# Sources of VectorE's two-tensor steps, and the place of the norm's root, in a two-layer attention kernel

## What was changed

Steps of VectorE that read two SBUF tensors are gone. The low half of q and k is taken from the PSUM bank, with the bias added, in one operation; a head's output is multiplied in place in its PSUM bank, ScalarE copies the high half from there and VectorE subtracts it from the bank; one DMA per quarter moves both halves. The low half of xn is computed by GpSimd. The root, twelve steps on VectorE from a bit-pattern seed with three Newton steps, becomes six on GpSimd: a power and one Newton step. GpSimd adds four chunks of head 3 instead of six in the passes but the last; TensorE sums the others. Steps are placed anew in the tables, and the DMA scratch is set to 4096.

```diff
-SUMS = 6
+SUMS = [6, 6, 6, 4, 6, 6, 6, 6]
-    0: ((4, 0), (4, 0), (4, 1, 1), (4, 1, 1)),
+    0: ((4, 0), (4, 0), (4, 1, 1), (4, 2, 0)),
...
-ROOT_AT = [(3, 2, 0), (3, 2, 0), (3, 2, 0), (3, 2, 0), (3, 2, 0), (3, 2, 0), (3, 2, 1), (3, 2, 1),
-           (3, 2, 1), (3, 3, 0), (3, 3, 0), (3, 3, 0)]
+ROOT_BEFORE = (3, 1)
-NORMED_AT = [((3, 5, 1), (3, 6, 0), (3, 6, 1)), ((3, 5, 1), (3, 6, 1), (4, 0, 0)),
-             ((3, 7, 1), (4, 0, 0), (4, 1, 1)), ((3, 7, 1), (4, 0, 1), (4, 1, 1))]
+NORMED_AT = [((3, 3, 0), (3, 3, 1)), ((3, 4, 0), (3, 4, 1)),
+             ((3, 5, 0), (3, 5, 1)), ((3, 6, 0), (3, 6, 1))]
+LOW_AFTER = [(3, 3), (3, 4), (4, 1), (4, 1)]
+HIGH_OUT_AT, LOW_OUT_AT = (5, 1), (6, 1)
@@ gpsimd
+            def root(i):
+                before = POOL_GN_STEPS * i
+                pool.wait_ge(gn_step, GN_STEPS * (i + 1))
+                nc.gpsimd.tensor_tensor(g_root[:, :], g_var[:, :], g_power[:, :], ALU.pow).then_inc(gn_root, 1)
+                pool.wait_ge(gn_root, before + 1)
+                nc.gpsimd.tensor_tensor(g_t1[:, :], g_root[:, :], g_root[:, :], ALU.mult).then_inc(gn_root, 1)
...
+            def low_norm(i, n):
+                pool.wait_ge(xn_whole, 4 * i + n + 1)
+                pool.wait_ge(xn_high, 4 * (i - 1) + n + 1)
+                nc.gpsimd.tensor_tensor(xn_lo[:, t, cols], whole_norm(t, u), xn_hi[:, t, cols].bitcast(F32),
+                                        ALU.subtract).then_inc(xn_split, 1)
@@ gpsimd, body
                     for a in range(1, sums_of(h, last) + 1):
+                        if (h, a) == ROOT_BEFORE and not last:
+                            root(i + 1)
...
+                            for k in [k for k, at in enumerate(LOW_AFTER) if at == (h, a)]:
+                                low_norm(i + 1, k)
@@ scalar
-                    act.wait_ge(gn_step, GN_STEPS * (i + 1))
+                    act.wait_ge(gn_root, POOL_GN_STEPS * (i + 1))
+            def head_out_high(i, h):
+                act.wait_ge(product_done, HEADS * i + h + 1)
+                wait(act, attn_in[h % 2], 64 * (4 * i + h // 2))
+                nc.scalar.copy(head_out[:, h % 2, 0, :], acc[h % 2][:, 0:TQ]).then_inc(head_high, 1)
@@ vector
-                nc.vector.tensor_tensor(head_out[:, h % 2, :], acc[h % 2][:, 0:TQ], rden[:, :],
-                                        ALU.mult).then_inc(head_done, 1)
+                nc.vector.tensor_tensor(acc[h % 2][:, 0:TQ], acc[h % 2][:, 0:TQ], rden[:, :],
+                                        ALU.mult).then_inc(product_done, 1)
+            def head_out_low(i, h):
+                dve.wait_ge(head_high, HEADS * i + h + 1)
+                nc.vector.tensor_tensor(head_out[:, h % 2, 1, :], acc[h % 2][:, 0:TQ], head_out[:, h % 2, 0, :].bitcast(F32),
+                                        ALU.subtract).then_inc(head_done, 1)
-                nc.vector.tensor_tensor(qk[:, tile, cols], qk[:, tile, cols], qk_hi[:, tile, cols].bitcast(F32),
-                                        ALU.subtract).then_inc(split_done, 1)
+                nc.vector.scalar_tensor_tensor(qk[:, tile, cols], proj_bank(k, prologue)[:, :], proj_bias(tile, layer),
+                                               qk_hi[:, tile, cols].bitcast(F32), ALU.add, ALU.subtract).then_inc(split_done, 1)
@@ tensor
                 if kinds[-1] == "qk":
-                    return qk_evac, 16 * i + 2 * kinds.count("qk")
+                    return split_done, 8 * i + kinds.count("qk")
```

More of the change, by code:

```diff
@@ L51 @@
 GROUP = C // 32
-SEED_FLIP, SEED_SCALE = 0x7FFFFFFF, 0.6785 * 2.0 ** -65
 LOADS = 6
-GN_STEPS = 23
+GN_STEPS = 12
+POOL_GN_STEPS = 6
 PROJ = 12
@@ L209, in attention_blocks @@
         const_set = sem("const_set")
+        power_set = sem("power_set")
         gn_step = sem("gn_step")
+        gn_root = sem("gn_root")
         gn_mean_mm = sem("gn_mean_mm")
@@ L223, in attention_blocks @@
         w_split = sem("w_split")
-        attn_high = sem("attn_high")
-        attn_split = sem("attn_split")
+        product_done = sem("product_done")
+        head_high = sem("head_high")
+        last_high = sem("last_high")
+        last_low = sem("last_low")
         slot_in = [sem(f"slot_in{s}") for s in range(SLOTS)]
@@ L261, in attention_blocks, with last_rows, last_product @@
         LAST_TILE, LAST_ROWS = head_rows(HEADS - 1)
-        ROWS_BEFORE = slice(0, LAST_ROWS.start)
-        def whole_last(u):
-            return psums[LAST_ROWS, 0, HALF * u:HALF * u + HALF]
+        def last_rows(part, j):
+            return attn[LAST_ROWS, part, LAST_TILE, TQ * j:TQ * j + TQ]
+        def last_product(j):
+            return acc[(HEADS - 1) % 2][D * j:D * j + D, 0:TQ]
         def last_bank(k):
@@ L295, in sums_before, with proj_bias @@
         def sums_before(i, h, last):
-            if last:
-                return SUMS * HEADS * i + sum(LAST_SUMS[:h])
-            return SUMS * (HEADS * i + h)
+            return sum(SUMS) * i + sum((LAST_SUMS if last else SUMS)[:h])
         def sums_of(h, last):
-            return LAST_SUMS[h] if last else SUMS
+            return LAST_SUMS[h] if last else SUMS[h]
+        def proj_bias(tile, layer):
+            b = {0: 0, 1: 2, 2: 1}.get(tile)
+            return b_late[:, :] if b is None else bs[:, layer, b:b + 1]
         def proj_bank(k, prologue):
@@ L336, in load @@
                 counts = [(score_mm, UNITS * (HEADS * i + h - SLOTS + 1)),
-                          *((qk_evac, 16 * i + 2 * half) for half in halves), *((split_done, 8 * i + half) for half in halves)]
+                          *((qk_evac, 8 * i + half) for half in halves), *((split_done, 8 * i + half) for half in halves)]
                 counts = [(s, v if isinstance(v, int) else sp.to_reg(v)) for s, v in counts]
@@ L370, in regroup @@
                 for j in range(QUARTERS):
-                    sp.dma_start(attn[rows, t, TQ * j:TQ * j + TQ].bitcast(F32),
-                                 head_out[D * j:D * j + D, h % 2, :]).then_inc(attn_in[h % 2], 16)
+                    sp.dma_start(attn[rows, :, t, TQ * j:TQ * j + TQ].bitcast(F32),
+                                 head_out[D * j:D * j + D, h % 2, :, :].bitcast(F32)).then_inc(attn_in[h % 2], 16)
             def take_values(i, j):
@@ L437, in _, with low_weights @@
         def _(pool):
+            def root(i):
[4 more added lines that the diff above has]
+                nc.gpsimd.tensor_tensor(g_t1[:, :], g_root[:, :], g_root[:, :], ALU.mult).then_inc(gn_root, 1)
+                pool.wait_ge(gn_root, before + 2)
+                nc.gpsimd.tensor_tensor(g_t2[:, :], g_t1[:, :], g_half[:, :], ALU.mult).then_inc(gn_root, 1)
+                pool.wait_ge(gn_root, before + 3)
+                nc.gpsimd.tensor_tensor(g_t3[:, :], g_t2[:, :], g_offset[:, :], ALU.add).then_inc(gn_root, 1)
+                pool.wait_ge(gn_root, before + 4)
+                nc.gpsimd.tensor_tensor(rstd[:, :], g_root[:, :], g_t3[:, :], ALU.mult).then_inc(gn_root, 1)
+                pool.wait_ge(gn_root, before + 5)
+                nc.gpsimd.tensor_tensor(shift_gn[:, :], g_mean[:, :], rstd[:, :], ALU.mult).then_inc(gn_root, 1)
+            def low_weights(layer):
+                for t in range(CT):
+                    pool.wait_ge(w_high, CT * layer + t + 1)
+                    nc.gpsimd.tensor_tensor(ws_lo[:, layer, t, :], whole_weights(layer, t),
+                                            ws_hi[:, layer, t, :].bitcast(F32), ALU.subtract).then_inc(w_split, 1)
+            def low_norm(i, n):
+                t, u = NORMED[n]
+                cols = slice(HALF * u, HALF * u + HALF)
+                pool.wait_ge(xn_whole, 4 * i + n + 1)
+                pool.wait_ge(xn_high, 4 * (i - 1) + n + 1)
+                nc.gpsimd.tensor_tensor(xn_lo[:, t, cols], whole_norm(t, u), xn_hi[:, t, cols].bitcast(F32),
+                                        ALU.subtract).then_inc(xn_split, 1)
             def body(i, last):
@@ L449, in body @@
                                                 ALU.add).then_inc(sum_done, 1)
+                        if not last:
+                            for k in [k for k, at in enumerate(LOW_AFTER) if at == (h, a)]:
+                                low_norm(i + 1, k)
+            nc.gpsimd.memset(g_power[:, :], -0.5).then_inc(power_set, 1)
+            nc.gpsimd.memset(g_offset[:, :], 1.5).then_inc(power_set, 1)
+            pool.wait_ge(power_set, 2)
+            root(0)
             for layer in range(LAYERS):
[L452 to L456, removed]
+                low_weights(layer)
             body(0, False)
@@ L460, in _, with evac @@
             body(ITERS - 1, True)
[L461 to L466, removed]
         @block.scalar
         def _(act):
[L471 to L478, removed]
+            def evac(i, k, layer, values, prologue=False):
                 kind, tile, u = PROJ_ORDER[k]
[L481 to L484, removed]
                 if k in (0, 8) and not (isinstance(i, int) and i == 0):
@@ L497, in evac @@
```

(104 more changed lines are left out.)

116 lines of the change are left out of this document (30 added, 86 removed), and 18 rows, old and new, of the table EARLY_AT.

## The computation

```python
def block(x, Wqkv, bqkv, Wp, bp):            # once per layer
    v = group_norm(x)                          # 32 groups of 8 channels, eps 1e-5
    q, k, v = split(einsum("oc,bct->bot", Wqkv, v) + bqkv)
    s = einsum("bhct,bhcs->bhts", q, k) / sqrt(32)
    o = einsum("bhts,bhcs->bhct", softmax(s), v)
    return x + einsum("oc,bct->bot", Wp, o) + bp
```

## The kernel as it stood

| what | value |
|---|---|
| time, median of 3 | 649.94 us (647.31 to 655.58) |
| span of the profiled execution | 645.9 us |
| TensorE busy | 601.9 us, 93% |
| VectorE busy | 522.2 us, 81% |
| GpSimd busy | 466.0 us, 72% |
| ScalarE busy | 365.2 us, 57% |
| chain that ended last, by engine | PE 78%, DVE 12%, issue 7%, ACT 1%, DMA 1% |

### Its profile

How to read it: one execution, slowest core, us unless ns; L and a number is a source line. 1 busy time by engine, 2 the same in 40 slices (tenths; PEclk the granted TensorE clock), 3 DMA queues, 4 the chain that set the end, 5 groups by cost and what they waited for, 6 DMA issues and landing times.

```text
span 645.9 us, 12763 instructions
## 1 busy us (share of the span) xinstructions
PE 601.9 (93%) x4162; PEld 323.0 (50%) x4162; DVE 522.2 (81%) x814; ACT 365.2 (57%) x679; POOL 466.0 (72%) x196
## 2 busy tenths in 40 slices
PE   2989997989999999798999899979999999999997
PEld 2555443445555555344565455534565555544434
DVE  6498999887689898977867789898777889787764
ACT  2625664646665744483656564447656665466673
POOL 3305898366787988657678598866778889788894
PEclk9898998589999999777999899979999999999999
DMA  7232222302223311230222422113232231224002
GB/s 277 62 86 49 51 58 58 74 2 50 66 58 104 70 45 28 54 74 9 51 58 59 127 59 50 26 42 74 47 70 55 72 87 32 55 64 126 10 9 75
DMA packets 21270, 40.75 MB, mean 63 GB/s; under 512 B 5968, under 2 KB 12240, under 8 KB 21200
## 3 DMA queue, kind: packets, MB, share of 16 engines
q1 hardware_dynamic: 21200, 39.88, 24.4%
HBM read 4.33 MB, written 2.10 MB: 10 GB/s over the span
## 4 chain that ended last, share of the span: by engine, by line
PE 78%; DVE 12%; issue 7%; ACT 1%; DMA 1%; DVEq 0%; SPq 0%; ACTq 0%
PE acc L941 20%; PE score_t L900 20%; PE score_q L917 18%; PE misc L970 13%; DVE max_part L625 4%; PE acc L959 3%; PE score_t L970 2%; DVE g_t L718 2%; DVE xn_lo L735 1%; PE acc L970 1%; DVE rstd L708 1%; PE misc L927 1%; DMA xs<-in_x 1%; DVE g_t L715 1%; DVE xs L659 1%
## 5 line engine op out<-in xcount | busy, mean ns | idle before, releaser
L448 POOL TENSOR_TENSOR psums<-psums,probs 128x1024 f32<-128x1024 f32 x154 | 376.0, 2441 | 48.7 <-ACT probs L561 34.7
L625 DVE TENSOR_REDUCE max_part<-score_q 128x1 f32<-128x512 f32 x512 | 329.4, 678 | 92.0 <-PE score_q L917 90.3
L561 ACT ACTIVATE probs<-score_t 128x512 f32<-128x512 f32 x496 | 273.5, 597 | 210.2 <-PE score_t L900 199.9
L917 PE MATMUL score_q<-k_stack,q_stack 96*128 96x512 f32 x512 | 213.4, 421 | 21.6 <-DVE max_part L625 20.5
L900 PE MATMUL score_t<-q_stack,k_stack 97*128 97x512 f32 x496 | 220.8, 448 | 2.5 <-issue 2.4
L941 PE MATMUL acc<-probs,v_now 128*32 128x256 f32 x2048 | 170.6, 406 | 0.5 <-ACT probs L561 0.5
L448 POOL TENSOR_TENSOR psums<-probs 128x1024 f32<-128x1024 f32 x32 | 77.5, 2421 | 106.7 <-ACT probs L561 106.0
L900 PEld LDWEIGHTS score_t<-q_stack,k_stack 97*128 97x128 f32 x496 | 95.9, 195 | 80.8 <-ACT probs L561 54.3
L917 PEld LDWEIGHTS score_q<-k_stack,q_stack 96*128 96x128 f32 x512 | 100.6, 197 | 49.9 <-DVE max_part L625 35.7
L941 PEld LDWEIGHTS acc<-probs,v_now 128*32 128x32 f32 x2048 | 41.1, 110 | 95.1 <-issue 53.0
L645 DVE RECIPROCAL rden<-acc 128x128 f32<-128x128 f32 x62 | 58.4, 945 | 5.1 <-PE acc L959 5.1
(11 more groups left out here) (121 smaller groups left out, 446.9 us busy)
## 6 DMA issues: line engine op xcount, KB each, us to landing
q_stack<-qk_hi SPq DMA_DIRECT2D x64, 128.0 KB, 2.3
k_stack<-qk_hi SPq DMA_DIRECT2D x64, 128.0 KB, 2.4
q_stack<-qk SPq DMA_DIRECT2D x32, 128.0 KB, 2.4
k_stack<-qk SPq DMA_DIRECT2D x32, 128.0 KB, 2.4
attn<-head_out SPq DMA_DIRECT2D x124, 32.0 KB, 1.8
v_now<-v_next SPq DMA_DIRECT2D x6, 512.0 KB, 3.2
xs<-in_x SPq DMA_DIRECT2D x4, 512.0 KB, 6.2
probs<-in_w SPq DMA_DIRECT2D x4, 512.0 KB, 6.3
```

The costliest lines, as they stand in the source:

```text
L448: nc.gpsimd.tensor_tensor(total, probs[:, 0, :] if a == 1 else total, probs[:, a, :], ALU.add).then_inc(sum_done, 1)
L561: nc.scalar.activation(probs[:, c, HALF * u:HALF * u + HALF], score_bank(i, h, c, u)[:, :], ACT.Exp, scale=SCALE).then_inc(exp_done, 1)
L625: nc.vector.tensor_reduce(max_part[:, h % 2, k:k + 1], score_q[(UNITS * h + k) % MAXBANKS][:, :], AX_X, ALU.max, negate=True).then_inc(max ...
L917: nc.tensor.matmul(score_q[g % MAXBANKS][:, :], q_stack[0:PARTS, slot, P * c:P * c + P], k_stack[0:PARTS, slot, HALF * u:HALF * u + HALF], ...
```

## Timing with the edit

Faster: a run takes 3.4% less time than it did.

The kernel after takes 626.14 us, median of 4 runs (620.34 to 634.18), against 648.8 us for the kernel before; the ratio is 0.9658, 95% interval 0.9586 to 0.973, so 3.4% less. Medians are over all runs of a kernel, while the ratios leave out runs in a slower state of the chip, here the one of 634.18 us. The profiled execution is the fastest of the four, 620.34 us with a span of 618.5 us at a mean granted clock of 0.991; two others have 0.978 and 0.981 and take 626 us.

A forecast was written before the change was run, and what follows sets the result against it. TensorE was taken to bound most of the span, VectorE's queue head 3 and the start of head 4 in the first three passes. 650 - 39 + 8 gave about 619 us; predicted 618 us, range 602 to 634.

The forecast's parts named there:

- The cause: Head 3 and start of head 4, first three passes: VectorE waits for GpSimd; TensorE waits 20.5 us for row maxima.
- Whenever it reads two SBUF tensors: VectorE waits for a whole GpSimd operation at such reads: the same step takes 0.16 or 2.19 us.
- The stalls and the low clock behind them, 35 us: Three 50 us stretches, heads 3 to 4: 20 us of idle TensorE plus 15 us for the low clock.
- the smaller stalls: Stalls elsewhere, at splits of q and k, attention output, the prologue's root and the tail: 4 us gained.
- the clock fell only behind those stalls: In the three stretches, mean granted clocks of 0.80, 0.80 and 0.93 were put down to the stalls alone.
- the list of what is given back: Costs of the change: denominators 3 us, bank misc 1 us, ScalarE's wait for the root 4 us; 8 us together.
- 3 us for denominators: Head 3 of three passes: TensorE sums two more chunks of denominators, about 3 us given back.
- 1 us for the bank: The bank misc is freed by VectorE instead of ScalarE: 1 us given back.
- 4 us for the root: ScalarE waits in order for GpSimd's six small operations: 1 to 2 us per pass, 4 us in all.
- The other side: GpSimd's root takes near 15 us, ScalarE and TensorE stand still in four roots: about 665 us; slower given 0.05.

## Review

### Why the prediction was nearly right, and where it was not

The prediction was 618 us with a range of 602 to 634 us, and 626.1 us was measured: the direction and the main cause held, the gain was a quarter to a third smaller than the 31 to 32 us forecast.

- **The cause: VectorE's reads of two SBUF tensors wait for GpSimd's operation, row maxima queue behind them, and TensorE behind those.** Shown. With VectorE's program unchanged and GpSimd kept quiet in heads 3 and 4, the kernel before took 621.3 us, a ratio of 0.9525, and the same steps fell from 1760 to 750 ns and from 849 to 336 ns. Four two-element steps per head with two SBUF inputs brought the new kernel from 626.1 to 687.9 us at a median of 941 ns each; with one input they took 144 ns and the kernel 623.5 us. The Trainium skill, page "SBUF — State Buffer", section "Who interferes with whom", says that GpSimd's only port pair is the one that it shares with VectorE, that this pair is an exclusive lock, and that a VectorE instruction with two SBUF inputs contends with a GpSimd instruction that reads SBUF. The trace agrees: a step of 0.16 us that met a sum took 2.19 us and ended at 268.61 us, the sum at 268.59 us.
- **"Whenever it reads two SBUF tensors" was too narrow.** The two steps of the root's seed read one SBUF tensor and write SBUF, and took up to 2.01 and 1.99 us in the kernel before. With the root alone put back on VectorE they were the only long ones of the second pass, 1.90 and 1.94 us, each ended 0.03 us behind one of GpSimd's sums, and the kernel took 639.7 us. The same section of the Trainium skill's page says that `tensor_scalar` can enter a mode that uses both ports and can then contend with GpSimd; these rows agree with it.
- **The stalls and the low clock behind them, 35 us.** This term held. In the kernel before with GpSimd kept quiet, the three stretches from head 3 to head 5 took 117.0 us together instead of 142.1, although TensorE summed eight more chunks of denominators in each, 0.43 us a chunk and 10.4 us in all, and head 2 of the first pass took 1.7 us less. That makes 37 us for the stalls and the low clock (an estimate from these rows). The start and the end of the new kernel gained 3.1 us, where the prediction had 4 us for the smaller stalls. The prediction says that the clock fell only behind those stalls; it was low in the start as well, 0.81 between 16 and 32 us.
- **The step that failed is the list of what is given back.** The prediction put it at 8 us: 3 us for denominators, 1 us for the bank, 4 us for the root. Between the two profiled executions it was about 13 us: 2.6 us for the denominators (two chunks more in three passes, 1.73 instead of 0.86 us), nothing seen for the root, and some 10 us for two things that the list left out.
- **Left out: the new chain of every head, about 5 us over the heads without stalls.** VectorE's product comes first, then ScalarE's copy of the high half, then the exponentials that queue behind it in order. ScalarE stood 28.8 us in front of those copies. Heads without projections, which TensorE had bounded alone, became 0.5 to 0.6 us longer (14.4 to 15.0, 14.5 to 15.1 us). With that copy alone placed one exponential later, they went back to 14.5 and 14.6 us and the kernel took 619.4 us; its ratio of 0.9602 (0.9481 to 0.9724) overlaps the 0.9658 of the change, so the lengths of the heads and not the time carry this. The profiled execution became 2.6 us shorter by it, about half of the 5 us; where the other half goes is open.
- **Left out: ScalarE in head 3, about 5 us.** In the first three passes this head took 19.3 us in the new kernel, against 18.5 us in the old one with the quiet GpSimd, where TensorE sums two chunks more (0.86 us): 1.7 us a pass. ScalarE was busy there without a gap from 252 to 260 us in the second pass, with the passes of xn that the new tables place between the exponentials, and TensorE waited 1.4 us in each of these heads for exponentials. No run moved these passes, so this is read from the trace and not shown.
- **The root's wait of 4 us was not there.** On GpSimd the power took 0.70 us and the five others 0.2 us each, 2.1 us from first to last; ScalarE waited for it once, 5.7 us in the start-up, and in no pass. The other side, 15 us for a root and 665 us, was far off, and its sum does not come out either: four such waits in place of the 4 us bring 619 to 675 us. That the root cost nothing set off a part of what the list left out; so far the nearness of the total is luck.
- **The bank misc freed by VectorE, 1 us.** In the new kernel TensorE waits for no split; for this bank it waits 2.5 us in six waits, for ScalarE's copy of the maxima, a wait that the kernel before did not have. It is a risk nevertheless: with only the low half of xn put back on VectorE the split stood behind a pair of 5.62 us, TensorE waited 11.1 us for the bank, and the ratio was 0.9925 (0.9872 to 0.9978), so less than 1% of gain was left.
- **What stays open.** The two profiled executions differ by 27.4 us, the medians by 22.7 us. Two other executions of the new kernel have clocks of 0.978 and 0.981 against 0.991 in the profiled one. Which short wait lowered the clock in those isn't in a trace. Two related kernels show what such a fall costs. With the added one-input steps it came in head 3, where ScalarE is busy throughout with the passes of xn, and the head took 22.3 instead of 19.3 us. With the low half of xn on VectorE it came in head 2, behind a wait of 1.35 us for an exponential, and the head took 23.6 instead of 17.8 us; the new kernel has the same wait of 1.35 us in this head, and its clock stayed at 1.00.

The main cause of the 3.4% is thus that VectorE no longer waits for GpSimd's running sum in heads 3 and 4. Net of what head 3 and the denominators give back, 29.3 us are gained there and in head 2 of the first pass, and 2.6 us in the start; about 5 us are given back in the other heads and 0.5 us are gained at the end, which makes the 27.4 us between the two profiled executions.

### What to carry to other kernels

When the same short VectorE operation shows two durations, lay GpSimd's timeline beside it. If the long ones end with a GpSimd operation, two cures worked here: taking the operand from PSUM or off VectorE (626.1 us, with what else the change moved), and changing the time at which GpSimd runs (621.3 us). The second was the smaller edit. A step that is cheap by itself is dear if a bank or the next engine's queue hangs on it, so look at who waits behind a moved step. After such a change, look at the stages that had no stall: a new handshake between two in-order queues cost 0.5 to 0.6 us there in each plain head, and in head 3, as far as the trace shows, ScalarE became the pace where VectorE had been it.

### What the runs showed of the hardware

In this case TensorE's clock dropped behind idle stretches and came back some microseconds later. In the kernel before, windows of 4 us in pass 2:

```profile
264.00:268.00 4.00, 2.10 (x14) 0.92 (x13) 3.93 (x4) 1.94 (x4) 3.92 (x2) 0.99 0.02 5
268.00:272.00 4.00, 2.12 (x7) 0.99 (x11) 3.79 (x13) 0.60 (x1) 0.70 (x2) 0.50 0.00 0
272.00:276.00 4.00, 4.00 (x21) 1.66 (x14) 4.00 (x7) 2.21 (x4) 3.10 (x2) 0.50 0.00 0
276.00:280.00 4.00, 4.00 (x15) 2.16 (x16) 2.12 (x5) 3.18 (x6) 2.86 (x2) 0.50 0.13 33
280.00:284.00 4.00, 4.00 (x25) 1.62 (x25) 2.90 (x6) 3.88 (x7) 1.35 (x1) 0.80 0.79 195
```

TensorE was busy 4.2 of 8 us up to 272; the granted clock went to 0.50, that is 1.2 GHz, and stayed there to 280 and beyond although the engine was busy without a gap from 272 on. A chunk (two scores, two for the maxima, eight products with the values) takes 1.7 us at full clock and 3.0 us at half. A stall of 4 us thus cost about as much again behind it, by these figures.

A shorter wait did so in one execution and not in another. TensorE waits in head 2 of pass 2, first in the kernel after, then in the one with the low half of xn on VectorE:

```profile
240.89 0.50 PE L841 MATMUL score_t<-q_stack,k_stack 97*128 97x512 f32 x1 [1.35 <-ACT probs L581]
```

```profile
246.94 0.51 PE L840 MATMUL score_t<-q_stack,k_stack 97*128 97x512 f32 x1 [1.35 <-ACT probs L569]
```

and the windows around them, in the same order:

```profile
240.00:244.00 4.00, 3.11 (x22) 1.69 (x24) 3.28 (x8) 2.88 (x6) 2.84 (x2) 1.00 0.14 34
244.00:248.00 4.00, 4.00 (x35) 2.14 (x38) 3.65 (x13) 2.55 (x6) 0.89 (x2) 1.00 0.72 164
```

```profile
244.00:248.00 4.00, 2.65 (x16) 1.25 (x16) 3.80 (x10) 1.75 (x4) 2.92 (x3) 1.00 0.23 54
248.00:252.00 4.00, 4.00 (x23) 2.00 (x22) 2.17 (x8) 1.89 (x4) 1.89 (x1) 0.51 0.41 96
252.00:256.00 4.00, 4.00 (x22) 1.80 (x15) 2.17 (x5) 1.19 (x2) 0.00 (x0) 0.50 0.74 166
```

The second execution ran at half clock until about 262 us, and the head took 5.8 us more.

Not expected either: GpSimd's two-element steps are short, 0.19 us, and its power 0.70 us; and a two-element VectorE step beside those short GpSimd steps was not held up (0.15 us at 109.99 us in the kernel with two-input steps).
